# One of every four adjacency tiles multiplied as three float32r products, in a graph layer on one core

### What is the reference?

```python
h = h_mul(x, embed)                         # exp0(log0(x) @ embed)
h = h_add(h, embed_bias[None, :])
neigh = exp_map_zero(adj @ log_map_zero(h))
out = h_mul(jnp.concatenate((x, neigh), axis=1), layer)
out = h_add(out, layer_bias[None, :])
x = _layernorm(x + out, axis=-1)
```

### What does the change do?

From pair 1 on (224 of the 256 units) the first tile of every unit is split. ScalarE rounds it to float32r (`a_high`), GpSimd subtracts that from the tile in place (`a_low`), and TensorE makes three float32r products of 128 x 512 from it: high x high, high x low and low x high; the same split is made once of the 16 matching tiles of L. The other three tiles stay f32. To make room there are seven slots instead of eight. The chain is spread over a pair and the start of the one behind it, with two sets of PSUM banks for it; half of its numbers lie in PSUM, y stays in PSUM between its first making and the residual, its squares are summed by ScalarE (`accum_out`) instead of two VectorE instructions per four tiles, and GpSimd makes the bias part of the residual for whole pairs. SyncE alone fills the first two slots, where it filled four.

```diff
-IN_SLOTS = 8
+IN_SLOTS = 7
+
+
+SPLIT_TILES = 1
+HIGH_SLOTS = 4
+HIGH_AHEAD = 3
+HIGH_L_AT = 20
+LOW_L_FIRST = 12
...
+AHEAD = 2 * PERIOD
+FIRST_EVEN, EVEN_PE, EVEN_ACT, LOAD_X = 30, 17, 16, 6
 PAIR_PE = dict(project=1)
-PAIR_ACT = dict(lift=0, v_tanh=4, log=7, tanh=10, store=20)
-PAIR_DVE = dict(sums=7, y=9, squares=10, log_argument=11, m_norm=13, coefs=15, residual=17, variance=18, shift=19)
-EVEN_PE, EVEN_ACT, LOAD_X = 17, 16, 21
-LAST_ACT = dict(v_tanh=21, log=23, tanh=25, store=31)
-LAST_DVE = dict(sums=22, y=23, squares=24, log_argument=25, m_norm=27, coefs=28, residual=29, variance=30, shift=31)
+PAIR_ACT = dict(lift=0, v_tanh=7, squares=12, log=17, tanh=22, store=AHEAD + 4)
+PAIR_DVE = dict(sums=6, y=11, log_argument=16, m_norm=21, coefs=26, residual=AHEAD, variance=AHEAD + 1,
+                shift=AHEAD + 2)
+PAIR_POOL = dict(rest=28)
+SHORT_ACT = dict(lift=0, v_tanh=7, squares=10, log=13, tanh=16, store=26)
+SHORT_DVE = dict(sums=6, y=10, log_argument=13, m_norm=16, coefs=19, residual=23, variance=24, shift=25)
+SHORT_POOL = dict(rest=21)
...
+            a_low.append(over(f"a_low_{i}", [P, GROUPS, STEP_COLS], F32R, next_place()))
             a_in.append(sb(f"a_in_{i}", [P, GROUPS, STEP_COLS]))
+        a_high = sb("a_high", [P, HIGH_SLOTS, SPLIT_TILES, ROWS], F32R)
+        L_at = next_place()
         L = sb("L", [P, ALL_TILES, D])
+        L_low = over("L_low", [P, ALL_TILES, D], F32R, L_at)
+        L_high_at = next_place()
+        L_high = sb("L_high", [P, PERIOD * SPLIT_TILES, D], F32R)
...
+        ps_v = [[psum[:, 2 + 3 * k + t // 3, (D + 1) * (t % 3):(D + 1) * (t % 3 + 1)] for t in range(V_TILES)]
+                for k in range(2)]
+        ps_rest = [psum[:, 4 + 3 * k, (D + 1) * (V_TILES % 3):ROWS] for k in range(2)]
+        ps_v_sq = [ps_rest[k][:, 0:V_TILES] for k in range(2)]
+        pair_numbers = [ChainNumbers(ps_rest[k][:, V_TILES:], pair_far, V_TILES) for k in range(2)]
+        block_numbers = [ChainNumbers(ps_rest[k][:, V_TILES:], block_far, BLOCK_TILES) for k in range(2)]
...
+        def is_split(u):
+            return u >= PAIR_UNITS
+
+        SPLITS = [u for u in range(PAIRS * PAIR_UNITS) if is_split(u)]
...
+        def chain_hooks(m, chain, pair_slots, short_slots, last_slots):
+
+            hooks = []
+            if m > 1:
+                hooks += [(at - AHEAD, action) for at, action in hooks_of(pair_slots, chain(m - 2)) if at >= AHEAD]
+            if m == PAIRS - 1:
+                hooks += hooks_of(short_slots, chain(m - 1))
+                hooks += hooks_of(last_slots, [h for h in chain(m) if h[0] in last_slots])
+            elif m > 0:
+                hooks += [(at, action) for at, action in hooks_of(pair_slots, chain(m - 1)) if at < AHEAD]
+            return hooks
...
                 def y_of_v():
-                    x2, rest = N.tmp[:, 0:n], N.tmp[:, n:2 * n]
+
                     dve.wait_ge(s["v_tanh"], c + 1)
-                    step(v.tensor_tensor(N.th, N.th, N.rsq[:, 0:n], ALU.mult))
+                    v.tensor_tensor(N.x2, N.th, N.rsq[:, 0:n], ALU.mult)
+                    step(v.tensor_tensor(N.v_th, N.th, N.rsq[:, 0:n], ALU.mult))
+                    v.tensor_tensor(N.rest, N.x2, N.v_dot, ALU.mult)
+                    step(v.tensor_tensor(N.sq, N.x2, N.v_th, ALU.mult))
+                    v.tensor_tensor(N.dot, N.rest, x_dot[:, of(tiles)], ALU.add)
+                    step(v.tensor_tensor(N.sq, N.sq, N.v_sq, ALU.mult))
+                    step(v.tensor_tensor(N.sq, N.sq, x_sq[:, of(tiles)], ALU.add))
                     for i, t in enumerate(tiles):
-                        last = v.scalar_tensor_tensor(out=y[:, t, :], in0=ps_v[ats[i]][:, 0:D],
-                                                      scalar=N.th[:, i:i + 1], in1=y[:, t, :],
+                        place = ps_v[k][ats[i]][:, 0:D]
+                        last = v.scalar_tensor_tensor(out=place, in0=place, scalar=N.v_th[:, i:i + 1], in1=y[:, t, :],
                                                       op0=ALU.mult, op1=ALU.add)
                     last.then_inc(y_made, 1)
-                    v.tensor_tensor(rest, N.th, v_dot, ALU.mult)
-                    step(v.tensor_tensor(x2, N.th, N.th, ALU.mult))
-                    v.tensor_tensor(N.dot, x_dot[:, of(tiles)], rest, ALU.add)
-                    step(v.tensor_tensor(x2, x2, v_sq, ALU.mult))
-                    step(v.tensor_tensor(N.sq[:, 0:n], x_sq[:, of(tiles)], x2, ALU.add))
-
-                def squares():
-                    dve.wait_ge(y_made, c + 1)
-                    for i in range(0, n, BLOCK_TILES):
-                        rows = y[:, of(tiles[i:i + BLOCK_TILES]), :]
-                        step(v.tensor_tensor(squared[:, :, :], rows, rows, ALU.mult))
-                        step(v.tensor_reduce(out=N.sq[:, n + i:n + i + BLOCK_TILES], in_=squared[:, :, :],
-                                             axis=AXIS.X, op=ALU.add))
...
                 def residual():
-                    dve.wait_ge(x_landed, QUADS * DMA * (min(c, PAIRS - 1) + 1))
-                    for i, at in enumerate(ats):
-                        last = v.scalar_tensor_tensor(out=x_rows[:, at, :], in0=b_layer[:, :],
-                                                      scalar=N.c_b[:, i:i + 1], in1=x_rows[:, at, :],
-                                                      op0=ALU.mult, op1=ALU.add)
-                    step(last)
+                    if n == V_TILES:
+                        dve.wait_ge(s["rest_made"], c + 1)
+                    else:
+                        dve.wait_ge(x_landed, QUADS * DMA * PAIRS)
+                        for i, at in enumerate(ats):
+                            last = v.scalar_tensor_tensor(out=x_rows[:, at, :], in0=b_layer[:, :],
+                                                          scalar=N.c_b[:, i:i + 1], in1=x_rows[:, at, :],
+                                                          op0=ALU.mult, op1=ALU.add)
+                        step(last)
                     for i, t in enumerate(tiles):
-                        last = v.scalar_tensor_tensor(out=y[:, t, :], in0=y[:, t, :],
+                        last = v.scalar_tensor_tensor(out=y[:, t, :], in0=ps_v[k][ats[i]][:, 0:D],
                                                       scalar=N.c_y[:, i:i + 1], in1=x_rows[:, ats[i], :],
                                                       op0=ALU.mult, op1=ALU.add)
                     last.then_inc(res_made, 1)
...
+            def refills(u):
+
+                g = u // 2 - 1 + IN_SLOTS
+                if u % 2 == 0 and IN_SLOTS <= g < PAIRS * PAIR_STEPS:
+                    act.wait_ge(unit_multiplied, u)
+                    load_adj(act, *divmod(g, PAIR_STEPS), QUADS_OF_ACT)
+
+            def high(u):
+                h = SPLITS.index(u)
+                slot, at = place(*divmod(u, PAIR_UNITS))
+                act.wait_ge(unit_turned, u + 1)
+                wait(act, unit_multiplied, PAIR_UNITS + h - HIGH_SLOTS + 1 if h >= HIGH_SLOTS else 0)
+                a.activation(a_high[:, h % HIGH_SLOTS, :, :].rearrange("p i (g r) -> p g i r", r=R),
+                             a_in[slot][:, :, columns_of(at)].rearrange("p g (i r) -> p g i r", r=R), ACT.Copy)\
+                    .then_inc(high_made, 1)
             def blocks(m, hooks):
                 for n in range(PAIR_UNITS):
-                    refills(m, n)
+                    u = PAIR_UNITS * m + n
+                    refills(u)
                     run(hooks, n)
+                    if u + HIGH_AHEAD in SPLITS:
+                        high(u + HIGH_AHEAD)
+
+            def high_L(w):
+                tiles, high = split_of(w)
+                act.wait_ge(unit_multiplied, 4 * (w // 2) + w % 2 + 3)
+                if w >= HIGH_BEHIND_NUMBERS:
+                    act.wait_ge(L_made, PERIOD)
+                a.activation(L_high[:, high, :], L[:, tiles, :], ACT.Copy).then_inc(L_high_made, 1)
...
+                def squares():
+                    act.wait_ge(y_made, c + 1)
+                    for i, t in enumerate(tiles):
+                        last = a.activation(lifted[:, i // UNIT_TILES, P * (i % UNIT_TILES):P * (i % UNIT_TILES + 1)], ps_v[k][t % V_TILES][:, 0:D], ACT.Square,
+                                            accum_out=N.y_sq[:, i:i + 1])
+                    last.then_inc(s["y_squared"], 1)
...
+            def low(u):
+                h = SPLITS.index(u)
+                slot, at = place(*divmod(u, PAIR_UNITS))
+                for i in range(SPLIT_TILES):
+                    columns = slice(at + R * i, at + R * (i + 1))
+                    rounded = a_high[:, h % HIGH_SLOTS, i, :].rearrange("p (g r) -> p g r", r=R)
+                    if i == 0:
+                        pool.wait_ge(high_made, h + 1)
+                    last = g_e.tensor_tensor(a_low[slot][:, :, columns], a_in[slot][:, :, columns],
+                                             rounded.bitcast(F32), ALU.subtract)
```

(112 more changed lines are left out.)

205 lines of the change are left out of this document (101 added, 104 removed).

### Where does the old version spend its time?

The page is one execution under the profiler, slowest core; times in us unless marked ns, Lnnn a source line. Parts: engine busy times, 40 slices in busy tenths (PEclk is TensorE's granted clock), DMA queues, the critical chain, the costliest instruction groups (busy, mean ns, idle before and its releaser), DMA issues.

```text
span 1004.9 us, 7956 instructions
## 1 busy us (share of the span) xinstructions
PE 950.4 (95%) x2624; PEld 457.0 (45%) x2624; DVE 829.7 (83%) x1531; ACT 136.1 (14%) x314; POOL 16.8 (2%) x22
## 2 busy tenths in 40 slices
PE   6949999999999999999999999999999999999980
PEld 6813444544444444444444444444444444444440
DVE  4799999499948999399948999399947999399966
ACT  5941300110100010010100010010100010011111
POOL 5000000000000000000000000000000000000000
PEclk9979999999999999999999999999999999999995
DMA  9999999999999999999999999999999999999100
GB/s 206 212 276 337 319 332 313 310 282 321 276 334 308 301 316 301 329 271 314 290 338 316 278 309 300 330 269 321 279 339 323 279 316 298 329 271 323 32 11 11
DMA packets 297273, 281.89 MB, mean 281 GB/s; under 512 B 9872, under 2 KB 297232, under 8 KB 297232
## 3 DMA queue, kind: packets, MB, share of 16 engines
q1 hardware_dynamic: 147008, 142.10, 52.7%
q10 hardware_dynamic: 150224, 139.28, 49.9%
HBM read 277.15 MB, written 4.19 MB: 280 GB/s over the span
## 4 chain that ended last, share of the span: by engine, by line
PE 90%; DVE 8%; ACT 1%; issue 1%; DMA 1%; ACTq 0%; DVEq 0%
PE psum L683 85%; DVE a_in L255 2%; PE psum L728 2%; PE psum L707 1%; PE psum L715 1%; DVE L L338 1%; PE psum L729 1%; PE psum L696 1%; DMA x_all<-x 1%; DVE L_numbers L329 0%; DVE L_numbers L272 0%; DVE L_numbers L270 0%; DVE L_numbers L271 0%; ACT y L603 0%; DVE block_numbers L272 0%
## 5 line engine op out<-in xcount | busy, mean ns | idle before, releaser
L683 PE MATMUL psum<-a_in,L 128*128 128x512 f32 x2048 | 885.3, 594 | 16.4 <-DVE L L338 14.4
L683 PEld LDWEIGHTS psum<-a_in,L 128*128 128x128 f32 x2048 | 388.5, 190 | 500.5 <-issue 475.8
L255 DVE STREAM_TRANSPOSE a_in<-a_in 128x2048 f32<-128x2048 f32 x256 | 573.1, 2285 | 12.5 <-DMA a_in<-adj 10.3
L393 DVE COPY v_numbers<-psum 128x8 f32<-128x8 f32 (+1 forms) x9 | 1.5, 161 | 107.8 <-PE psum L729 107.8
L576 ACT ACTIVATE lifted<-psum 128x512 f32<-128x512 f32 x16 | 9.6, 597 | 440.8 <-issue 431.4
L603 ACT ACTIVATE y<-y,v_numbers 128x128 f32<-128x128 f32 x64 | 25.6, 481 | 116.2 <-PE psum L683 71.9
L728 PE MATMUL psum<-w_v,lifted 128*128 128x129 f32 x128 | 27.7, 306 | 1.2 <-ACT lifted L577 1.2
L728 PEld LDWEIGHTS psum<-w_v,lifted 128*128 128x128 f32 x128 | 20.6, 191 | 9.2 <-issue 6.7
L551 ACT ACT_TABLE_LOAD x12 | 15.4, 1283 | 50.1 <-PE psum L683 38.5
L567 ACT ACTIVATE L<-L,L_numbers 128x128 f32<-128x128 f32 x64 | 18.9, 386 | 11.7 <-DVE L_numbers L376 11.7
L555 ACT ACT_TABLE_LOAD x11 | 14.1, 1283 | 45.5 <-PE psum L683 45.5
(11 more groups left out here) (183 smaller groups left out, 307.7 us busy)
## 6 DMA issues: line engine op xcount, KB each, us to landing
a_in<-adj SPq DMA_DIRECT2D x264, 512.0 KB, 10.0
a_in<-adj ACTq DMA_DIRECT2D x248, 512.0 KB, 12.0
x_rows<-x ACTq DMA_DIRECT2D x32, 128.0 KB, 9.1
x_all<-x SPq DMA_DIRECT2D x28, 128.0 KB, 5.8
out<-y ACTq DMA_DIRECT2D x28, 128.0 KB, 5.5
x_all<-x ACTq DMA_DIRECT2D x4, 128.0 KB, 6.5
out<-y ACTq DMA_DIRECT2D x8, 64.0 KB, 1.8
w_embed<-embed ACTq DMA_DIRECT2D x1, 64.0 KB, 2.7
```

The costliest lines, as they stand in the source:

```text
L255: v.transpose(unit, unit).then_inc(unit_turned, 1)
L683: last = t_e.matmul(bank, L[:, UNIT_TILES * w + i, :], a_in[slot][:, :, at + R * i:at + R * (i + 1)], start=w == 0 and i == 0, stop=w == P ...
```

### How fast was the old version?

| | us |
|---|---|
| median of 3 runs (lowest to highest) | 1008.26 (1008.12 to 1012.27) |
| the profiled execution | 1006.71 |
| its span in the trace | 1004.9 |
| PE busy in it (TensorE matmuls) | 950.4 (95%) |
| DVE busy (VectorE) | 829.7 (83%) |
| ACT busy (ScalarE) | 136.1 (14%) |
| POOL busy (GpSimd) | 16.8 (2%) |
| bytes moved by DMA | 281.89 MB, mean 281 GB/s |

### What did the forecast say?

The prediction took TensorE to bound the kernel where the change acts. From 1008 us it took 48 saved by split units and added 4 (3 for stalls, 1 for the last chain): 964 us, range 951 to 990.

### Did it help?

Faster: a run takes 1.2% less time than it did.

| | before | after |
|---|---|---|
| median of the runs (lowest to highest) | 1008.19 (1007.17 to 1012.27), 4 | 996.59 (995.95 to 997.89), 4 |
| ratio after / before | | 0.9879, 95% interval 0.985 to 0.9908 |
| span of the profiled execution | 1004.9 | 994.6 |
| first product of a unit starts | 64.9 | 66.1 |
| last product of the last unit ends | 975.3 | 952.9 |

The kernel became 11.6 us faster, where 44 us had been forecast.

What follows compares the result with a forecast made beforehand.

Steps and rivals of the forecast that it cites:

- The direction: Whole kernel: chances 0.89 for faster by over 0.5%, 0.03 for within 0.5%, 0.08 for slower by over 0.5%.
- TensorE sets the time in the steady stretch: Steady stretch: TensorE is busy 120.0 of 120 us at granted clock 1.00, while VectorE has 101.2.
- the DMA queues hold: Loads must bring some 315 GB/s, 324 with x and the output; queues that moved 347 hold with 7% to spare.
- VectorE's transposes are not slowed: VectorE transposes in 2.29 us a unit; with its chain about 87 us of a 107 us pair are busy.
- A split unit saves 216 ns: In 224 units, three float32r products of 216 ns replace two f32 of 432: 864 ns become 648, saving 48 us.
- 3 us for stalls when pair 1 begins with little lead: Start of pair 1: stalls from little lead add 3 us to the time.
- 1 us for the last chain: Last chain: its four squares, made by ScalarE one after the other, add 1 us.
- The subtraction and the rounding: Each split unit: GpSimd's subtraction of 256 numbers takes about half of 1.04 us, ScalarE's rounding about 0.45 us.
- The strongest way to slower: Float32r at f32's two cycles a column adds 432 ns to 224 units, 97 us: about 1105 us; slower overall 0.08.
- The milder miss: Float32r pace of 240 to 270 ns from weight loads, or stretches starved by transpose, rounding and subtraction: 980 to 995 us.

### Why was the prediction wrong?

The prediction said 964 us (951 to 990) and the kernel took 996.6. The direction was right, and so were these steps: TensorE sets the time in the steady stretch (busy 120 of 120 us), the DMA queues hold (320 GB/s moved, up to 324 expected), VectorE's transposes are not slowed (2280 against 2285 ns). The main cause of the outcome is that TensorE won 34.5 us on its units, and a later start, the last pair and the end behind it gave 24 of them back. In microseconds of the profiled spans: the last product would come 34.5 earlier without stalls (975.3 to 940.8, as the kernel with all splits, wide steps in its last pair and the second chain behind the units shows it). It came 12.1 later than that, of which 1.6 were there from the first product on (66.1 against 64.5, in two kernels that are the same up to there, so a difference of executions) and 10.5 were lost in the last pair, and the part behind it became 12.1 longer. That leaves the measured 10.3.

- **A split unit saves 216 ns: too much.** The prediction put three float32r products of 216 ns in place of two f32 instructions of 432 and got 48 us over 224 units. A float32r product of 512 columns took 233 ns, and an f32 instruction takes 429 in a stream (the last 18 of the kernel before took 7.89 us, the last of them 0.59, which is 17 spacings of 429). The 432 was busy time over count for the whole kernel, with its slow start in it: the first forty instructions took 19.37 us, about 481 ns each. So a unit fell by 159 ns, from 3.43 to 3.28 us, which over 224 units is 35.6 us; 34.5 were seen. This term misses 13.5 us. With each product on 256 columns the pace was 115 ns, so it is the columns that are paid for, 0.45 to 0.46 ns each, and not the weight load. The Trainium skill, page "TensorE: Matmul & The Clock Gate", section "Wait — 56ns, not 53.3ns?", gives 215.7 ns from one warm product of 512 columns to the next. For float32r this trace does not agree: it has 233 ns, and the measurement decides.
- **"3 us for stalls when pair 1 begins with little lead": the wrong place and the wrong size.** Between 100 and 182 us, into pair 1, TensorE waited 1.8 us for transposes, and 2.0 in the kernel before. The stalls are in pair 7, the last. There two chains run among the units, the second in steps of two or three units, and each step is a round from VectorE to ScalarE and back. ScalarE must also round tiles three units ahead, which wants VectorE ahead, and the units are shorter. TensorE waited 7.4 us for transposes there, in three waits of 2.0, 2.5 and 2.9 us. With the last pair's first chain in the wide steps of the other pairs and the second chain behind the units, there was no such wait: the last product ended at 940.8 instead of 952.9 us and the kernel took 988.6 us. Neither the steps nor the rounding did it alone. The kernel before has two chains there too, the second in steps of one or two units, and its TensorE did not wait. With the same two chains in the same steps and no unit split anywhere, TensorE did not wait in the last pair at all. With the splits of that pair alone taken away, one wait of 3.2 us stayed, and the last product came at 952.4, where 946 would follow without stalls (940.8 and 32 units at 0.16 us more); half of the difference was there when the pair began. It is the chains' steps together with split units that use up VectorE's lead. Whether the narrow steps or the second chain among the units weigh more was not separated.
- **"1 us for the last chain": it missed an order, not a duration.** The store of block 14 stands ahead of the lift of block 15 (ScalarE's copy of the last finished block, which the last projection waits for) in ScalarE's order. In the kernel before, VectorE was done with block 14 before the units ended (the store began at 970.0, the lift came with the last product). The change puts block 14's coefficients to shift all at unit 31, so the store began at 959.7, 6.7 us behind the last product, and the lift at 963.24. With no unit split at all, the new chain cost 8.5 us (1015.8 against 1007.3), and 7.5 of them went when that store was put behind the lift (1008.3). In the kernel with splits the same edit cut the stretch from the last product to the end from 41.7 to 31.1 us in the profiled execution; its ratio was 0.9838 against 0.9879, with times that scatter too far to settle the gain. TensorE, idle for eleven microseconds, then made the last projection at half clock (granted clock 0.50, 3.6 us against 1.9), which is the rest of the longer end.
- **The subtraction and the rounding were priced too low.** The prediction gave GpSimd half of 1.04 us for 256 numbers and ScalarE 0.45 us. The split tile has 512 numbers a partition, and the two took 1.27 and 0.63 us. That lengthens the way from a transpose to its float32r products by about 0.9 us. In the steady stretch that cost nothing. In the last pair, two units took 3.65 us instead of 3.28, since their float32r products began only when the subtraction was done, at 907.3 and 942.1 us. How much of the stalls shorter ones would take away was not tested.
- **The strongest way to slower, float32r at two cycles a column, did not come about**: 233 ns is 1.1 cycles a column at 2.4 GHz. The milder miss named, a pace of 240 to 270 ns or starved stretches with 980 to 995 us, was nearest to what happened, but the place of the stalls was not seen.

The clock's part is read from rows: the granted clock was 1.00 while TensorE was busy throughout, and fell behind the waits of 2.0 and 2.5 us, where six f32 instructions took 4.54 and 4.41 us instead of 2.74; behind the wait of 2.9 us they took 2.84. By the same page of the Trainium skill, section "What's actually happening", the gate passes clock pulses by how busy TensorE has been recently. The trace agrees in that the grant fell only where TensorE had waited, though not at each wait. Of the 10.5 us lost in the last pair the waits are 7.4, and the three slower groups behind them add up to 3.6 (1.80, 1.67 and 0.10). Two late subtractions add 0.75, and the kernel it is compared with lost 1.1 us there to a late lift, so the lower clock stands for about a third of the loss.

### What carries over to other kernels?

When one engine's work shrinks in the steady state, look at what ran hidden under its old pace at the end: draw the order of each engine in the last stage, and ask of every in-order item whether the next critical one stands behind it. A chain that is spread for smoothness over a stage must be folded up in the last one, and with shorter units around its steps that can cost more than doing a part of it openly behind the end: here 988.6 us with the second chain behind the end, and 996.6 with it among the units. Price a product by the spacing in a stream of its own kind and type, not by busy time over count for the whole kernel.

### What did the runs show of the hardware?

A float32r product costs about 0.455 ns a column in these traces: 233 ns for 512 and about 115 ns for 256. In the kernel with products of 256 columns its weight load is still listed with 190 ns, at a pace of 115 ns, so a listed load can be longer than the spacing of the products:
```profile
236.55 0.19 PEld L857 LDWEIGHTS psum<-a_high,L_low 128*128 128x128 f32 x1
```
Shorter products made the kernel slower: with 256 columns the unit wanted 2.9 us, and the time rose to 1012.0 us, where the kernel after took 996.6. Two windows of it, and TensorE's largest wait between 182 and 830 us (us in total, times, longest):
```profile
290.00:398.00 108.00, 101.75 (x328) 53.30 (x327) 91.48 (x143) 30.13 (x66) 46.08 (x38) 0.98 1.11 330
722.00:830.00 108.00, 96.12 (x292) 50.42 (x291) 83.22 (x116) 28.34 (x63) 41.07 (x33) 0.92 1.10 293
```
```profile
PE psum L855 <- POOL a_low L784: 37.6, 10, 6.3
```
TensorE waited for GpSimd's difference ten times, the mean granted clock fell to 0.92, and fewer instructions were done in the later window (292) than in the earlier (328). This kernel was timed once; whether the loads (330 GB/s) or ScalarE's rounding gave way first was not tried.

ScalarE's issuing of loads is not free either. Four loads of 128 KB took it 1.8 us in the last pair (924.6 us), when few others were under way (32 GB/s over 920 to 953), and 3.5 to 5.9 us in the pairs before, where the queues moved some 320 GB/s. In the kernel with the store behind the lift they took 7.0 us once (at 638 us), and TensorE lost 2.1 us in the stretch around that (614 to 722 us), in one wait for GpSimd's difference and one for a lift. That the one caused the other is not shown.

Two of the edits of the kernel after scatter (986.6 to 1012.8 and 991.5 to 1000.9 us), while the kernel after itself (995.95 to 997.89) and the one with wide steps (987.67 to 989.38) do not. What makes the stalls of one execution longer than those of another stays open.
